# The opening in the order of its data, and the second half of the last item on VectorE

### Which function is being tuned?

```
# h: embedding, plus the expert of the token's domain
base = emb_table[token_ids];  dom = domain_map[token_ids]
h = base + sum_d 0.1 * (base @ W_exp[d].T) @ W_proj[d].T * (dom == d)

# attention with a state of 16 x 16 per head (16 heads)
q, k, v = split(layernorm(h) @ Wqkv.T + b);  k = k / 4
state = retention * state + Gamma * outer(v_t, k_t)     # for each t
y_t   = (W_static + state) @ q_t
h = h + y @ out_w.T + out_b

# feed-forward, quantised per token and per channel
x = layernorm(h);  s = max(|x|) / 127;  x_q = round(x / s)
h = h + (x_q @ w_q.T) * s * w_s + bias
```

### What does the change do?

All five calendars are new. In slot -1 the domain row comes before the expands, the two masks and statistics before the preparation of the weights on VectorE, and the scaling of the bias later on ScalarE; the gathers of later items wait for the second correction; there are more wake matmuls (products that nobody reads). In the last item, second half, VectorE normalises (normal), quantises (whole) and makes the last addition (last_out), and the first head group's half of the output projection is issued earlier (attn_pre). The middle slots shift by a few places. The diff is cut to the opening, the last slots and the new functions.

```diff
-WAKE = 10
+WAKE = 18
...
 PE_CALENDAR = """
-    -1: wake 0.8, base_t 0.0, base_t 0.1, expand 0.0, dom 0.0, expand 0.1, corr 0.0, corr 0.1, xhat_t 0.0, wake 0.10,
-    xhat_t 0.1, v 0.0, k 0.0, q 0.0, v 0.1, k 0.1, base_t 1.0, q 0.1; 0: dom 1.0; 2: base_t 1.1, expand 1.0, expand
...
-    3.1; 123: pair1 3.1; 126: fix 3.1; 127: wake 3.10; 139: attn 3.0, attn 3.1, wake 3.20, xq_t 3.0, ffn 3.0, xq_t
-    3.1, ffn 3.1, wake 3.6
+    -1: base_t 0.0, base_t 0.1, wake 0.4, dom 0.0, expand 0.0, expand 0.1, corr 0.0, corr 0.1, wake 0.16, xhat_t 0.0,
+    wake 0.8, xhat_t 0.1, wake 0.3, v 0.0, k 0.0, q 0.0, v 0.1, k 0.1, base_t 1.0, q 0.1; 0: dom 1.0; 1: base_t 1.1;
...
+    2.0; 119: xq_t 2.1, ffn 2.0, ffn 2.1; 122: pair0 3.1; 123: pair1 3.1; 127: fix 3.1; 134: wake 3.8; 135: attn_pre
+    3.0; 136: attn 3.0; 138: attn_pre 3.1, attn 3.1, wake 3.36; 139: xq_t 3.0, wake 3.4, wake 3.5, ffn 3.0, xq_t 3.1,
+    wake 3.3, ffn 3.1
 ACT_CALENDAR = """
-    -1: sigmoid 0.0, base_t 0.0, base_t 0.1, domain 0.0, b_scale 0.0, dom 0.0, w_scale 0.0, sqrt1 0.0, xhat 0.0, sqrt1
-    0.1, xhat_t 0.0, xhat 0.1, xhat_t 0.1, v 0.0, k 0.0, q 0.0, bo_hi 0.0, v 0.1, bo_mid 0.0, k 0.1, w_round 0.0,
-    bo_lo 0.0, domain 1.0, q 0.1; 2: base_t 1.0; 4: dom 1.0; 5: base_t 1.1; 7: w_t 0.0; 8: sqrt1 1.1, w_t 0.1; 9: xhat
...
-    117: quant 2.1; 119: y 3.0, xq_t 2.1; 139: y 3.1, sqrt2 3.0, xhat2 3.0, sqrt2 3.1, quant 3.0, xhat2 3.1, xq_t 3.0,
-    quant 3.1, xq_t 3.1
+    -1: sigmoid 0.0, base_t 0.0, domain 0.0, base_t 0.1, dom 0.0, w_scale 0.0, sqrt1 0.0, xhat 0.0, sqrt1 0.1, xhat_t
+    0.0, xhat 0.1, xhat_t 0.1, bo_hi 0.0, w_round 0.0, v 0.0, bo_mid 0.0, b_scale 0.0, k 0.0, bo_lo 0.0, q 0.0, v 0.1,
+    k 0.1, domain 1.0, q 0.1; 4: base_t 1.0, dom 1.0; 6: base_t 1.1; 7: w_t 0.0, w_t 0.1; 8: sqrt1 1.1; 9: xhat 1.0;
...
+    2.0; 120: quant 2.1; 123: xq_t 2.1; 127: y 3.0; 139: y 3.1, sqrt2 3.0, xhat2 3.0, sqrt2 3.1, quant 3.0, xq_t 3.0,
+    xq_t 3.1
 DVE_CALENDAR = """
-    -1: w_ret 0.0, mask 0.0, w_comb 0.0, mask 0.1, stat1 0.0, w_amax 0.0, rstd1 0.0, stat1 0.1, rstd1 0.1, w_coll 0.0,
-    bo_less 0.0, w_lag 0.0, bo_less2 0.0, w_int 0.0; 1: mask 1.0, qk 0.0; 3: mask 1.1; 5: stat1 1.0, gv0 0.0, gv1 0.0;
...
-    scaled 2.0; 117: scaled 2.1; 120: gv0 3.1; 121: gv1 3.1; 133: stat2 3.0, rstd2 3.0; 135: stat2 3.1, amax 3.0,
-    rstd2 3.1; 137: amax 3.1; 138: scaled 3.0, scaled 3.1
+    -1: w_ret 0.0, mask 0.0, mask 0.1, stat1 0.0, rstd1 0.0, stat1 0.1, rstd1 0.1, w_amax 0.0, w_comb 0.0, bo_less
+    0.0, bo_less2 0.0, w_int 0.0, w_coll 0.0, w_lag 0.0; 2: mask 1.0, qk 0.0; 3: mask 1.1; 5: stat1 1.0, gv0 0.0; 6:
...
+    scaled 2.0, scaled 2.1; 120: gv0 3.1; 121: gv1 3.1; 134: stat2 3.0; 135: rstd2 3.0, stat2 3.1, amax 3.0, rstd2
+    3.1, normal 3.1, amax 3.1, whole 3.1, scaled 3.0, scaled 3.1, last_out 3.1
 POOL_CALENDAR = """
-    -1: gathers 0.1, gathers 0.0, decays 0.0, gathers 2.0, gathers 1.0, gathers 1.1; 20: after 0.1; 24: gathers 3.0,
...
+    -1: gathers 0.1, gathers 0.0, decays 0.0, after 0.1, gathers 2.0, gathers 1.0, gathers 1.1; 21: gathers 2.1; 28:
...
             def bias(c, _):
-                pool.wait_ge(s_xhat[1], 2 * c + 2)
+                pool.wait_ge(s_xhat[1], 2 * c + (2 if c < NC - 1 else 1))
+                if c == NC - 1:
+                    pool.wait_ge(s_last, 1)
...
             def amax(c, h):
-                dve.wait_ge(s_xhat[1], 2 * c + h + 1)
+                if (c, h) == (NC - 1, 1):
+                    dve.wait_ge(s_last, 1)
+                else:
+                    dve.wait_ge(s_xhat[1], 2 * c + h + 1)
...
+            def normal(c, h):
+                dve.wait_ge(s_rstd[1], 2 * c + h + 1)
+                dve.wait_ge(s_out, 2 * c + h - 1)
+                for t in (2 * h, 2 * h + 1):
+                    last = dve.tensor_scalar(tmp_b[:, t, :], tok[:, TT * c + t, :], rstd[:, 1, t:t + 1],
+                                             nmr[:, 1, t:t + 1], ALU.mult, ALU.add)
+                last.then_inc(s_last, 1)
+
+            def whole(c, h):
+                dve.wait_ge(s_amax, 2 * c + h + 1)
+                for t in (2 * h, 2 * h + 1):
+                    last = dve.tensor_scalar(tmp_b[:, t, :], tmp_b[:, t, :], xinv[:, t:t + 1], ROUND, ALU.mult, ALU.add)
+                link(last)
+                filled(dve, "xq_t", c - 1, h)
+                two = slice(2 * h, 2 * h + 2)
+                dve.tensor_scalar(xq[:, two, :], tmp_b[:, two, :], -ROUND, None, ALU.add).then_inc(s_last, 1)
+
+            def last_out(c, h):
+                dve.wait_ge(s_h2b, c + 1)
+                dve.wait_ge(s_out, 2 * c + h)
+                taken(dve, "ffn", c, h)
+                x = tok[:, TT * c + 2 * h:TT * c + 2 * h + 2, :]
+                dve.tensor_tensor(x, x, tmp_o[:, 2 * h:2 * h + 2, :], ALU.add).then_inc(s_out, 1)
...
-            def attn(c, h):
-                bank = scratch("attn", c, h)
-                pe.wait_ge(s_yt, HG * (c + 1))
+            def attn_pre(c, h, bank=None):
+                if bank is None:
+                    bank = scratch("attn", c, h)
+                    pe.wait_ge(s_yt, HG * c + 1)
...
-                    x = scr_two[bank][:, i, :]
-                    for hg in range(HG):
-                        last = pe.matmul(x, y_t[:, hg, P * t:P * t + P], wo[:, hg, :],
-                                         start=False, stop=(hg == HG - 1), skip_group_check=True)
+                    pe.matmul(scr_two[bank][:, i, :], y_t[:, 0, P * t:P * t + P], wo[:, 0, :],
+                              start=False, stop=False, skip_group_check=True)
+
+            def attn(c, h):
+                if c < NC - 1:
+                    bank = scratch("attn", c, h)
+                    pe.wait_ge(s_yt, HG * (c + 1))
+                    attn_pre(c, h, bank)
+                else:
+                    bank = use["attn", c, h][0]
+                    pe.wait_ge(s_yt, HG * (c + 1))
+                for i in range(2):
+                    t = 2 * h + i
+                    last = pe.matmul(scr_two[bank][:, i, :], y_t[:, 1, P * t:P * t + P], wo[:, 1, :],
+                                     start=False, stop=True, skip_group_check=True)
                 last.then_inc(s_full[bank], 1)
```

More of the change, by code:

```diff
@@ L59 @@
 PE_CALENDAR = """
-    -1: wake 0.8, base_t 0.0, base_t 0.1, expand 0.0, dom 0.0, expand 0.1, corr 0.0, corr 0.1, xhat_t 0.0, wake 0.10,
-    xhat_t 0.1, v 0.0, k 0.0, q 0.0, v 0.1, k 0.1, base_t 1.0, q 0.1; 0: dom 1.0; 2: base_t 1.1, expand 1.0, expand
-    1.1, w_t 0.0; 6: corr 1.0, pair0 0.0; 7: pair1 0.0; 8: corr 1.1; 11: w_t 0.1, w_row 0.0; 12: fix 0.0; 15: xhat_t
-    1.0, xhat_t 1.1; 17: v 1.0, k 1.0; 19: v 1.1; 21: k 1.1; 24: pair1 0.1; 27: pair0 0.1; 28: q 1.0, fix 0.1; 31:
-    base_t 2.0, base_t 2.1; 35: dom 2.0, expand 2.0, expand 2.1; 38: pair0 1.0; 39: corr 2.0; 41: q 1.1; 42: corr 2.1,
@@ L65 @@
[L65 to L69, removed]
@@ L70 @@
-    106: pair1 3.0; 107: attn 2.0; 108: attn 2.1; 118: fix 3.0, xq_t 2.0, ffn 2.0; 120: xq_t 2.1, ffn 2.1; 122: pair0
-    3.1; 123: pair1 3.1; 126: fix 3.1; 127: wake 3.10; 139: attn 3.0, attn 3.1, wake 3.20, xq_t 3.0, ffn 3.0, xq_t
-    3.1, ffn 3.1, wake 3.6
+    -1: base_t 0.0, base_t 0.1, wake 0.4, dom 0.0, expand 0.0, expand 0.1, corr 0.0, corr 0.1, wake 0.16, xhat_t 0.0,
+    wake 0.8, xhat_t 0.1, wake 0.3, v 0.0, k 0.0, q 0.0, v 0.1, k 0.1, base_t 1.0, q 0.1; 0: dom 1.0; 1: base_t 1.1;
@@ new lines @@
+    2: expand 1.0, expand 1.1, w_t 0.0; 4: corr 1.0; 6: pair1 0.0; 7: pair0 0.0; 8: corr 1.1; 10: w_t 0.1; 11: w_row
+    0.0; 14: fix 0.0; 15: xhat_t 1.0; 16: xhat_t 1.1; 17: k 1.0; 18: v 1.0; 22: v 1.1; 23: k 1.1; 25: pair0 0.1; 26:
+    pair1 0.1; 29: q 1.0; 31: fix 0.1, base_t 2.1, base_t 2.0; 35: dom 2.0, expand 2.0, expand 2.1; 37: pair0 1.0; 39:
+    corr 2.0; 41: q 1.1, corr 2.1; 43: pair1 1.0, attn 0.0; 44: xhat_t 2.0; 45: attn 0.1; 46: xhat_t 2.1, v 2.0; 47: v
+    2.1, k 2.0; 49: k 2.1; 50: fix 1.0; 51: xq_t 0.0; 55: xq_t 0.1, ffn 0.0, ffn 0.1; 58: pair0 1.1; 59: pair1 1.1;
@@ new lines @@
+    61: q 2.0; 63: fix 1.1, base_t 3.1, base_t 3.0; 67: dom 3.0, expand 3.0, expand 3.1; 69: pair0 2.0; 71: corr 3.0;
+    73: q 2.1, corr 3.1; 75: pair1 2.0, attn 1.0; 76: xhat_t 3.0; 77: attn 1.1; 78: xhat_t 3.1, v 3.0; 79: v 3.1, k
+    3.0; 81: k 3.1; 82: fix 2.0; 83: xq_t 1.0; 87: xq_t 1.1, ffn 1.0, ffn 1.1; 90: pair0 2.1; 91: pair1 2.1; 93: q
+    3.0; 95: fix 2.1; 101: pair0 3.0; 105: q 3.1; 107: pair1 3.0, attn 2.0; 109: attn 2.1; 114: fix 3.0; 115: xq_t
+    2.0; 119: xq_t 2.1, ffn 2.0, ffn 2.1; 122: pair0 3.1; 123: pair1 3.1; 127: fix 3.1; 134: wake 3.8; 135: attn_pre
@@ L78 @@
[L78 to L82, removed]
@@ L83 @@
-    79: xhat2 1.0, xhat2 1.1; 80: v 3.1, k 3.0; 83: quant 1.0; 84: k 3.1, xq_t 1.0; 85: quant 1.1; 87: y 2.0, xq_t
-    1.1; 94: q 3.0; 103: y 2.1; 106: q 3.1; 108: sqrt2 2.1; 111: xhat2 2.0, xhat2 2.1; 115: quant 2.0; 116: xq_t 2.0;
```

(51 more changed lines are left out.)

### What did one profiled run look like?

The page is one execution under the profiler, slowest core; times in us unless marked ns, Lnnn a source line. Parts: engine busy times, 40 slices in busy tenths (PEclk is TensorE's granted clock), DMA queues, the critical chain, the costliest instruction groups (busy, mean ns, idle before and its releaser), DMA issues.

```text
span 267.7 us, 7625 instructions
## 1 busy us (share of the span) xinstructions
PE 224.4 (84%) x3184; PEld 164.6 (61%) x3184; DVE 213.3 (80%) x438; ACT 87.4 (33%) x181; POOL 186.8 (70%) x98
## 2 busy tenths in 40 slices
PE   5948588888899989999889999997987838868935
PEld 5836555556568576676757766685554726537924
DVE  2039824998988888989999999898999889995741
ACT  7210438500523120245831022476102035200270
POOL 5960004999989799993998499949792999920042
PEclk9967799999999999999999999999999997979976
DMA  5582013630043922003620204075003140020002
GB/s 159 134 262 77 0 42 92 201 118 26 4 115 100 254 89 81 2 2 94 190 76 2 97 24 119 2 189 138 34 2 121 39 120 2 0 81 2 0 1 78
DMA packets 19442, 21.24 MB, mean 79 GB/s; under 512 B 2416, under 2 KB 13904, under 8 KB 19408
## 3 DMA queue, kind: packets, MB, share of 16 engines
q1 hardware_dynamic: 18640, 18.65, 23.5%
q0 software_dynamic: 768, 2.11, 3.0%
HBM read 14.98 MB, written 5.77 MB: 77 GB/s over the span
## 4 chain that ended last, share of the span: by engine, by line
PE 48%; DVE 19%; issue 14%; POOL 7%; ACT 5%; DMA 3%; SPq 2%; DVEq 0%; ACTq 0%; POOLq 0%
PE scr L914 9%; PE y_ps L1048 7%; PE w_ps L1031 6%; PE scr L928 6%; POOL uu L434 4%; PE scr L904 3%; DVE zz L832 3%; PE scr L868 3%; PE scr L891 3%; PE scr L967 3%; PE scr L943 2%; DVE tok_dom L632 2%; DVE bn L635 2%; POOL tok_dom L385 2%; PE q_ps L994 2%
## 5 line engine op out<-in xcount | busy, mean ns | idle before, releaser
L434 POOL TENSOR_TENSOR uu<-vg,kk 128x1024 f32<-128x1024 f32 x64 | 149.7, 2374 | 47.0 <-DMA vg<-v_far 43.0
L832 DVE TENSOR_TENSOR zz<-e_hg,q_ps 128x1524 f32<-128x1524 f32 x32 | 55.3, 1728 | 0.0
L803 DVE TENSOR_TENSOR_SCAN e_hg<-decay,w_ps 128x512 f32<-128x512 f32 x32 | 39.0, 1217 | 2.7 <-PE w_ps L1031 2.1
L1031 PE MATMUL w_ps<-uu,comb 128*32 128x128 f32 x1024 | 35.2, 278 | 3.9 <-POOL uu L434 3.9
L1031 PEld LDWEIGHTS w_ps<-uu,comb 128*32 128x32 f32 x1024 | 27.5, 112 | 11.7 <-issue 6.8
L1048 PE MATMUL y_ps<-zz,coll 128*32 128x128 f32 x768 | 28.7, 285 | 6.1 <-DVE zz L832 6.1
L1048 PEld LDWEIGHTS y_ps<-zz,coll 128*32 128x32 f32 x768 | 20.4, 113 | 19.3 <-DVE zz L832 8.7
L393 POOL TENSOR_TENSOR tok_dom<-tok_dom,bf 128x1024 f32<-128x1024 f32 x4 | 8.7, 2182 | 21.5 <-ACT tmp_b L522 21.5
L818 DVE TENSOR_TENSOR zz<-e_hg,q_ps 128x512 f32<-128x512 f32 x32 | 21.8, 681 | 0.0
L891 PE MATMUL scr<-emb_t,wexp 128*128 128x256 f32 x64 | 16.8, 417 | 4.3 <-issue 3.6
L385 POOL DMA_INDIRECT tok_dom<-in_table,ids_sb x16 | 15.6, 975 | 6.5 <-issue 4.1
(11 more groups left out here) (113 smaller groups left out, 367.8 us busy)
## 6 DMA issues: line engine op xcount, KB each, us to landing
vg<-v_far SPq DMA_DIRECT2D x32, 256.0 KB, 4.4
v_far<-v_sb SPq DMA_DIRECT2D x8, 256.0 KB, 3.3
out_h<-tok_dom SPq DMA_DIRECT2D x8, 256.0 KB, 2.2
k_far<-kk SPq DMA_DIRECT2D x12, 128.0 KB
k_sb<-k_far SPq DMA_DIRECT2D x4, 384.0 KB, 3.3
wexp<-in_w_exp SPq DMA_DIRECT2D x1, 256.0 KB, 2.7
tok_dom<-in_table,ids_sb POOLq DMA_INDIRECT x16, 4.1
wproj<-in_w_proj SPq DMA_DIRECT2D x1, 256.0 KB, 3.8
```

What stands on the lines that cost most here:

```text
L434: pool.tensor_tensor(uu[:, g % NU, two], v_of.to_broadcast(shape), k_of.to_broadcast(shape), ALU.mult).then_inc(s_u, 1)
L803: dve.tensor_tensor_scan(states(g).rearrange("p a m -> p (a m)"), decay[:, NA * n:NA * (n + 1)].rearrange("p a m -> p (a m)"), w.rearrange ...
L832: dve.tensor_tensor(z, e.to_broadcast(shape), q.to_broadcast(shape), ALU.mult).then_inc(s_z, 1)
L1031: last = pe.matmul(w_ps[32 * hp:32 * hp + 32, g % NW, a], comb[:, NA * n + a, hp], uu[:, g % NU, hp, a], start=True, stop=True, skip_group ...
```

### How fast was the old version?

| | before |
|---|---|
| time, median of 3 runs | 270.64 us (267.92 to 271.67) |
| profiled execution: time, span | 269.56 us, 267.7 us |
| mean granted TensorE clock | 0.955 of full speed |
| TensorE busy | 224.4 us, 84% |
| VectorE busy | 213.3 us, 80% |
| GpSimd busy | 186.8 us, 70% |
| ScalarE busy | 87.4 us, 33% |
| chain that ended last | PE 48%, DVE 19%, issue 14%, POOL 7%, ACT 5% |

### What was expected?

Two chains without slack, the opening and the last item's ending, with TensorE nearly full between them, were taken as the bound: 270.6 less 7.5 and 3.5 is 259.6, with transfer losses 260.0 us, range 256.0 to 265.5.

### What happened to the run time?

Faster: a run takes 3.5% less time than it did.

| | before | after |
|---|---|---|
| time, median of 10 runs | 269.25 us (266.64 to 271.67) | 259.68 us (257.95 to 261.83) |
| ratio, 95% interval | | 0.9648 (0.9599 to 0.9697) |
| profiled execution: time, span | 269.56 us, 267.7 us | 259.72 us, 257.8 us |
| mean granted TensorE clock | 0.955 | 0.98 |
| start to first outer product | 43.99 us | 36.49 us |

The change is faster by 3.5%. The three stretches at the foot divide the 9.9 us between the two spans: the opening gave 7.50, the middle 1.01, the ending 1.39.

The account below looks back on a forecast made before the run.

Parts of the forecast that it names:

- the opening: Start to first outer product: reordering brings the first outer product to 36.5 us instead of 43.99, 7.5 us gained.
- the middle: First outer product to last item's ending: TensorE, busy 21.55 of 22.00 us, hands on whatever lead it gets.
- the ending: End of the last item: projection half in advance, VectorE passes and fewer handovers, less wake matmuls, give about 3.5 us.
- losses: Some of the lead lost on transfers: 0.4 us, taking the sum of 259.6 to 260.0 us.
- three obstacles: Old opening: domain row behind bias weights, second expand behind first mask, second mask behind comb; mask moves to 16 to 17 us.
- The projection half in advance: Last item's ending: half of a 1.89 us projection is done in advance, 0.95 us gained.
- the earlier start of the second normalisation: Ending: it started about 0.9 us after its statistics because ScalarE was quantising the first half.
- VectorE's normalising, rounding and conversion: Ending, second half: three passes cost about 1.3 us on VectorE instead of 2.9 on ScalarE.
- The wake matmuls between the halves: Ending, on TensorE between the last item's two halves: they take back 0.5 us.
- The strongest case against it: Reordered middle opens waits like the 4.9 us one, once in three items: about 274.5 us; chance of slower 0.03.

### Why was the prediction right, and where one term was not?

The forecast was 260.0 us; 259.68 were measured. It counted 7.5 us for the opening and 3.5 for the ending, set 0.4 aside for losses, and let a middle that TensorE fills hand the lead on.

**Main cause: the order of the opening.** The kernel before with only the new opening took 261.7 us, ratio 0.9704: 8.0 of the 9.6 us gained (by the interval 5.9 to 10.1). In the trace of the changed kernel the first outer product starts at 36.49 us instead of 43.99, the 7.5 us of the forecast. So close a hit is luck. TensorE begins the product for v 9.1 us earlier (26.27 instead of 35.38), and 1.6 of that are lost while v is written to memory and read back: from the issue of the reload to the first outer product 5.18 us pass (31.31 to 36.49), before 3.55 (40.44 to 43.99). In the kernel with only the new opening it was 3.67, and the first outer product came at 35.18. Why the reload took longer was not tried.

**What in the opening does it: right in kind.** The prediction named three obstacles in the old order: the domain row behind the bias weights, the second expand behind the first mask, and the second mask behind the building of comb. The second mask now starts at 15.61 us instead of 23.99 (forecast: 16 to 17). Putting only comb back between the two masks moved the first outer product to 43.15 us and the time to 265.86; the other two, kept in that run, brought the first outer product only 0.8 us. But comb is not enough either: with VectorE's order alone changed in the kernel before, the second mask waited for the second expand until 20.42 us and the first outer product came 3.0 us earlier. Each obstacle hides behind the other: 3.0 and 0.8 us one by one, 7.5 together. Part of what comes together is TensorE's clock, granted at 0.72 of full speed between 14 and 26 us before and at 1.00 after; its share was not tried by itself.

**The middle: right, with a part not seen.** The lead of 7.5 us at the first outer product grew to 8.5 at the last copy of y_t (237.22 instead of 245.73 us). The prediction expected a little loss there. A likely source, not shown by itself, is one that it did not price: nearly all of VectorE's preparations now end before GpSimd's outer products begin. Before, those of the feed-forward weights (ws_diag and wf) and a pass of the output bias ran beside them in 4.34, 2.58 and 1.92 us; after, the same take 0.48, 0.42 and 0.42. The first scan moved by 11.0 us (53.72 to 42.72), not 7.5. Of these 11.0 us 9.5 were left at the first copy of y_t (74.6 instead of 84.1 us) and 8.5 at the last, so the stretch behind the first scan does lose some, as was expected. How much such an overlap costs was shown by changing VectorE's order alone in the kernel before: its steps then wait for ScalarE's old order, six passes (coll) take 12.27 us beside GpSimd instead of 3.70, and although the first outer product comes 3.0 us earlier, at 40.98, the time rises to 280.81 us, 4.2% slower. By the Trainium skill (SBUF — State Buffer, section "SBUF: two separate sides") an operation of VectorE with two inputs in SBUF and one of GpSimd that reads SBUF lock one another out of a shared pair of ports for a whole instruction; the trace agrees, since one such pass took 2.82 us in the median there and 0.69 alone, beside outer products of 2.37 us. In these traces passes with one input were held up too: wf took 2.58 us beside them and 0.42 alone.

**The ending: the step that missed.** The forecast 3.5 us were 1.39 in the traces, and the kernel before with only the new ending gained 1.6 us (268.12 us, ratio 0.9939). The projection half in advance was sized right: 0.86 us between the last copy of y_t and the first statistics, forecast 0.95. So was the earlier start of the second normalisation, a further 0.9. What missed lies behind it: from there to the end of the last addition the forecast leaves some 1.6 us of gain, but the stretch grew from 8.68 us (256.47 to 265.15) to 9.05 (246.20 to 255.25). Two terms were mis-sized:

- VectorE's normalising, rounding and conversion were priced at 1.3 us (the row it went by, 0.38 us for 416 columns, gives 1.4 for three passes of 512) and took 2.75 (0.74, 1.58, 0.43). With GpSimd's bias addition moved behind the rounding, the middle figure fell to 0.61: the prediction had put nothing down for GpSimd working beside it.
- The wake matmuls between the halves were priced at 0.5 us. Each shows as two records of about 0.11 us, so the 36 ahead of the first half's transposes run for 8.04 us, past the 247.19 at which that half is ready, and nine more stand in the way after it; the second half, ready at 250.15 us, is taken up at 251.75, 1.6 us late. Taking the nine out shortened the stretch by 1.13 us at unchanged matmul times.

With the rounding made faster alone the time did not measurably move (259.28 us), because TensorE was still behind its wake matmuls: from the second normalisation to the end of the last addition it was 9.05 us with and without. What both mends bring together, and what fewer than the 36 wake matmuls would cost in clock, was not tried.

**The total.** The gain was forecast at 10.6 us and is 9.9 between the two traces: the ending's missing 2.1 us, less 1.4 by which the middle did better (1.0 gained where 0.4 lost were forecast). Between the medians it is 9.6 (269.25 less 259.68). The time itself came out closer still, and that is luck: the forecast started from 270.64 us, the median of the kernel before in three runs, and in ten it was 269.25. The strongest case against it, new waits in the moved middle, did not come about: the chain that ended last has one long new wait there, 3.66 us for the transfer of k at 184.82, but the 4.90 us one of the kernel before at 201.76 is gone, and the stretch took 200.73 us instead of 201.74.

### What carries over to other kernels?

Where an engine works strictly in its order, put what feeds the next engine first and preparations behind it, and move the orders of all engines together: the new VectorE order is part of a gain of 8 us with the other engines' new orders, and cost 11 us with their old ones. Several obstacles in a row hide one another, so a run that takes away one of them does not show what it is worth with the others gone. In this kernel preparations on VectorE did best when they were over before GpSimd started its stream of outer products. Price matmuls that only keep TensorE awake by their records in the trace, and see that they end before the data comes that the engine is to take up.

### What did the runs show of the hardware?

- The same pass of VectorE (128x512, both inputs in SBUF) took 0.69 us alone and 2.82 in the median beside GpSimd's outer products. Products with one input in PSUM (128x1524) kept their 1.73 us beside the same stream.
- TensorE's granted clock between 14 and 26 us was 0.72 of full speed in the kernel before, where TensorE was busy for 7.44 of 12 us, a mean between its two levels of 1.2 and 2.4 GHz, and 1.00 after, where it was busy for 11.91, wake matmuls among them (before, then after):

```profile
14.00:26.00 12.00, 7.44 (x21) 5.86 (x22) 8.04 (x11) 1.21 (x3) 3.78 (x4) 0.72 0.56 174
14.00:26.00 12.00, 11.91 (x86) 11.16 (x84) 9.16 (x33) 3.62 (x8) 3.68 (x4) 1.00 0.48 138
```

Eight expand passes took 3.75 us there before, sixteen took 3.67 in the changed kernel; so part of the opening's gain is clock. An estimate from these rows: the second expand ended about 1.9 us earlier by it (3.75 less half of 3.67), of the 8.4 by which the second mask moved. The clock was not changed by itself.
